# The order of two interleaved streams of steps, written as run lengths instead of computed from weights

## The chip, the core and the metric

One core of a Trainium2 chip runs the whole program. The metric is the device time in microseconds (us) of one execution; for the kernel before it is the median of three executions. Five engines work side by side, each through its own queue and strictly in the queue's order: TensorE (PE; its weight loads are shown as PEld), VectorE (DVE), ScalarE (ACT), GpSimd (POOL) and SyncE (SP), which issues most of the transfers. They meet only at semaphores: an instruction waits until a count is reached, and all that stands behind it in its queue waits with it.

## What is computed

Two layers over 2048 tokens of width 128, in float32:

```
xn = layernorm(x);  x = x + attention(xn) + moe64(xn)
xn = layernorm(x);  x = x + mamba(xn) + moe16(xn)
```

`attention` has 16 heads of width 8 with rotary positions, a causal band of 64 keys with a softmax of its own, and a second softmax over every 64th key. `moe64` has 64 experts of width 64 (top 6 out of 4 of 8 groups) and one shared expert. `mamba` runs two state blocks in a row. Each is an input projection, a causal convolution over 4 taps, a selective scan over the sequence with 16 states per channel (256 channels), a gate, an output projection and a two-layer MLP, with an RMS norm after it; a last RMS norm closes the two. `moe16` mixes 16 square expert matrices by a router's softmax (top 6).

## The kernel before

The tokens are worked through in four chunks of 512, and each chunk in tiles of 128. Everything is written out by hand as steps. A step has a name, a chunk and a count, and a small function of that name on each engine that takes part in it. `run_chunks` walks one list of steps for all engines, and each engine's queue gets the instructions of its own functions in the order of that list. So the list alone decides, engine by engine, what stands ahead of what; the semaphores keep the data right whatever the order.

There are two streams of steps.

- The token stream: `res_T` and `x1` (add layer 0's result), `ln_*` (layer norms), `fr_*` (router of the 16 experts), `qk` and `v` (projections of the next chunk), `ffn` (the 16 experts, one step each), `rt_*` (router of the 64 experts), `att` 0 to 22 (attention, pipelined over three steps), `o_*` (its output), and `moe` 0 to 32 (the shared expert, then 32 pairs of experts).
- The state stream: for each of the two state blocks `m_in` to `m_c` (projections, convolution, step sizes), 17 `scan` steps, then `y_end` to `v_turn` (gate, output, MLP) and `rms_*`; after the second, a third `rms_*` and `final`, which forms the output and stores it.

In a middle chunk (there are three such stretches, `merged(0)` to `merged(2)`) the state stream of chunk c runs beside the rest of the token stream of chunk c, which ends with its `ffn`, followed by attention and `moe` of chunk c + 1. Each stretch has 114 token steps and 89 state steps. The last chunk has 32 token steps (no next chunk) and the same 89 state steps. A first list, `first_chunk`, comes before them.

Before the change, `merge` gives every step a weight from a table, `COST`, and places it on a time line. The state stream starts when the first seven token steps (`end0`) are done and is stretched so that both streams end together; the steps are then sorted by their middles. In the last chunk nothing is stretched, so all token steps stand in the first part and 74 state steps follow alone.

What the steps put on the engines, by line of the kernel before:

- `att`: PE scores (L541, L547, L552), transposes of the probabilities (L477), products with the values (L575, L580); DVE maxima (L1129) and copies of the transposed probabilities (L1146), every fifth step also five small operations that close a tile (L1151 to L1166); ACT exponentials (L876, L880).
- `moe`: PE two products into the experts (L646, L648), one that spreads the routing weights (L655) and one out of them (L631); ACT a tanh (L904); DVE three products (L1261, L1270, L1272). Step 0 is the shared expert (L637, L638, L1267).
- `scan`: POOL the addends (L1593), ACT two decays (L980, L988), DVE two recurrences (L1432, L1436) and the product with a row C (L1445) of the step ahead; PE spreads the row (L767) and sums the products by transposing them (L742).
- `ffn`: PE a product that spreads the gate (L691) and one with the expert (L681); DVE one product (L1356).
- `m_conv`: eight DVE operations (L1367, L1371). `m_dt`: PE L728 and L732. `m_exp`: ACT L951 and L953, DVE L1398 to L1406. `m_soft`: ACT L962, DVE L1412 and L1415. `m_c`: DVE L1380 to L1387. `fr_logit`: PE L667, DVE L1285.
- `final`: PE four transposes, DVE L1485 and L1489, then ACT stores. The ACT queue waits there for DVE.

Transfers are issued by SP in the same order: weights of the expert pairs into a ring of four (`moe`), and rows of B into a ring of four (`m_soft`, `scan`).

Of the kernel before, what the change touches and what calls it, by code (L numbers as in the profile page):

```python
# [51 lines left out]
COST = {  # L52
    "ln_var": 2, "ln_std": 2, "ln_norm": 2.05, "ln_turn": 2, "ln_T": 2, "qk": 3, "v": 2, "att": 4,
    "o_turn": 1, "o_T": 1, "o_out": 0.95, "rt_logit": 2, "rt_top": 0.6, "rt_turn": 1, "rt_T": 1, "moe": 3.2,
    "res_T": 2.99, "x1": 6.2, "fr_logit": 2, "fr_softmax": 3.73, "fr_gate": 2.5, "fr_turn": 2, "fr_T": 2,
    "ffn": 1.62, "ffn_out": 2, "m_turn": 3, "m_T": 3, "m_in": 3, "m_xz": 3, "m_conv": 3, "m_silu": 3,
    "m_b": 3, "m_c": 3, "m_dt": 3, "m_exp": 3, "m_soft": 3, "scan": 3.2, "y_end": 3, "y_copy": 3,
    "y_turn": 3, "y_gate": 3, "m_out": 3, "m_outT": 3, "m_w1": 3, "m_gelu1": 3, "m_w2": 3, "m_gelu2": 3,
    "v_turn": 3, "rms_sum": 3, "rms_squares": 3, "rms_std": 3, "rms_out": 3, "final": 3.15,
}  # L60
# [35 lines left out]
def build(nc, t, out):  # L96
    ctx = ExitStack()
    with ctx:
# [252 lines left out]
        def states(c):  # L351
            out = steps(c, start_m, 0, FIRST) + row(c, "scan", DS + 1) + steps(c, end_m, 0, MIDDLE)
            out += steps(c, "m_turn m_T " + start_m, 1, MIDDLE) + [(name, c, DS + 1 + n, w) for name, c, n, w in row(c, "scan", DS + 1)]
            return out + steps(c, end_m, 1, LAST) + steps(c, rms + " final", LAYERS, LAST)

        def length(steps):
            return sum(step[3] for step in steps)

        def merge(tokens, after, others, stretch=None):

            def timed(steps, done, rate):
                for name, c, k, w in steps:
                    yield done + rate * w / 2, name, c, k
                    done += rate * w
            stretch = stretch or BALANCE * (length(tokens) - after) / length(others)
            return sorted(list(timed(tokens, 0, 1)) + list(timed(others, after, stretch)))

        def merged(c):
            now, following = router(c), start0(c + 1)
            beside = now[:2] + following[:4] + now[2:4] + following[4:6] + now[4:6] + following[6:7] + now[6:] + following[7:]  # L370
            tokens = end0(c) + beside + ffn_steps(c) + layer0(c + 1)
            return merge(tokens, length(end0(c)), states(c))

        def last_chunk(c):
            return merge(end0(c) + router(c) + ffn_steps(c), length(end0(c)), states(c), 1)

        seen = [(name, 0) for name in ("g_stat", "g_std", "g_norm", "g_turn", "g_T", "g_kv", "g_rot")]
        def first_chunk():
            steps = start0(0)
            out = steps[:3]  # L380
            for n, step in enumerate(steps[3:]):
                out += [step] + [(name, 0, k, 0) for name, k in seen[n:n + 1]]
            return out + layer0(0) + [("decay", 0, 0, 0)]
# [1325 lines left out]
```

How the kernel before makes its waits and increments, by code:

```python
            def experts(c, n):  # L418
                if n >= RING:
                    sp.wait_ge(moe_d.sem, moe_d.at(c, 1 + PER * (n - RING + 1)))
                else:
                    sp.wait_ge(moe_d.sem, moe_d.at(c, 0))
                sp.dma_start(ring[:, n % RING], e_dram[:, n]).then_inc(w_in[n % RING].sem, 16)
# [5 lines left out]
            def v(c, half):  # L430
                if half == 0 and c + 1 < CHUNKS:
                    sp.wait_ge(qk_rot.sem, qk_rot.at(c, 16))
                    sp.dma_start(tab[:, :, 0:N(c + 1)], tab_of(c + 1)).then_inc(tab_in.sem, 16)
# [5 lines left out]
            def x1_step(c, _):  # L439
                if c + 1 < CHUNKS:
                    sp.wait_ge(x1_ok.sem, x1_ok.at(c, 1))
                    sp.dma_start(xin[:, 0:T(c + 1), :], tiles_of(t["x"], c + 1)).then_inc(x_in.sem, 16)
# [5 lines left out]
            def m_b(c, l):  # L448
                sp.wait_ge(b_src_ok.sem, b_src_ok.at(c, l + 1))
                sp.dma_start(t["b_rows"][c * LAYERS + l, :, 0:N(c)], b_src[:, 0:N(c)]).then_inc(b_stored.sem, 16)
# [1 line left out]
            def b_load(c, i):  # L452
                sp.wait_ge(dbu_ok.sem, dbu_ok.at(c, 2 * max(i - B_RING + 1, 0)))
                l, s = divmod(i, DS)
                sp.dma_start(b_row[:, i % B_RING, 0:N(c)], t["b_rows"][c * LAYERS + l, s, 0:N(c)].partition_broadcast(P))\
                    .then_inc(b_in[i % B_RING].sem, 16)
# [1 line left out]
            def m_soft(c, l):  # L458
                sp.wait_ge(b_stored.sem, b_stored.at(c, 16 * (l + 1)))
                for s in range(B_RING):
                    b_load(c, l * DS + s)
```

## Time and profile before

| | |
|---|---|
| median of 3 executions | 1685.42 us (1678.89 to 1688.52) |
| the profiled execution | 1679.03 us, its span 1677.2 us |
| span up to chunk 0's `x1` | 229.6 us |
| three middle stretches, `x1` to `x1` | 396.5, 395.9 and 399.6 us |
| last chunk, from its `x1` | 255.6 us |
| mean granted TensorE clock | 0.814 |

The profile is one execution, read from the span's start at 0. A line of the page's first part gives the busy time of each engine over the whole span. The view by stretches cuts the span at chosen times and gives for each stretch its length, then for PE, PEld, DVE, ACT and POOL the busy time with the number of instructions, then the granted TensorE clock as a share of full speed, the mean share in use of the transfer engines, and GB/s. A row of the timeline gives start, duration, engine, line, operation, output and inputs, shapes and count; where its engine had stood idle before it, the end of the row has that time and what ended it.

### The profile page before, as it was taken

What the parts mean: (1) busy time and instruction counts of PE and PEld (TensorE: products, weight loads), DVE (VectorE), ACT (ScalarE), POOL (GpSimd) and SP (SyncE); (2) the same over time, 40 slices, a digit from 0 to 9 for tenths busy, and PEclk for the clock granted to TensorE, in tenths of its full rate; (3) what the DMA queues carried; (4) which work ended last, traced back from release to release, by engine and by line L of the source; (5) the groups of instructions that cost most, each with busy time, mean ns of one, the idle gap of its engine ahead of it and who ended that gap; (6) DMA issues with size and microseconds to landing.
All of it is one profiled execution on the core that took longest, in us unless ns stands there. A gap on an engine that the chain in (4) does not pass through costs nothing. (4 is left out here: it accounts for less than half of the span.)

```text
span 1677.2 us, 17433 instructions
## 1 busy us (share of the span) xinstructions
PE 1250.9 (75%) x5745; PEld 705.0 (42%) x5745; DVE 1243.1 (74%) x2032; ACT 577.6 (34%) x1269; POOL 414.6 (25%) x224
## 2 busy tenths in 40 slices
PE   5999974789867885579957796478976698675364
PEld 2774431347533432246733443234753343233142
DVE  4456759965599776994679975996559977895793
ACT  1332223235533224225433223332553322432431
POOL 3000004710054002740034200571005400251360
PEclk9559986897779997898669998789677999776656
DMA  6001211200012111110012121110001211110110
GB/s 194 3 1 47 71 40 51 75 1 1 5 63 77 47 55 47 48 51 1 1 45 66 56 60 38 55 47 1 2 7 61 82 43 49 41 61 0 47 54 7
DMA packets 49209, 71.44 MB, mean 43 GB/s; under 512 B 7744, under 2 KB 29664, under 8 KB 48992
## 3 DMA queue, kind: packets, MB, share of 16 engines
q1 hardware_dynamic: 47008, 69.28, 13.6%
q10 hardware_dynamic: 2112, 1.05, 0.2%
q8 instruction: 46, 0.75, 0.2%
q14 instruction: 43, 0.35, 0.1%
HBM read 69.00 MB, written 1.31 MB: 42 GB/s over the span
## 5 line engine op out<-in xcount | busy, mean ns | idle before, releaser
L1593 POOL TENSOR_TENSOR dBu<-du,b_row 128x1024 f32<-128x1024 f32 x120 | 298.3, 2486 | 216.0 <-DVE hs L1436 211.0
L980 ACT ACTIVATE pm<-dt,w_a_neg 128x512 f32<-128x512 f32 x128 | 88.5, 692 | 382.2 <-DVE hs L1432 381.9
L767 PE MATMUL pm<-bc_p,w_sel_bc 96*128 96x512 bf16 x128 | 58.4, 456 | 184.7 <-DVE hs L1445 165.1
L1436 DVE TENSOR_TENSOR_SCAN hs<-dA,state,dBu 128x512 f32<-128x512 f32 x128 | 174.7, 1365 | 0.0
L1432 DVE TENSOR_TENSOR_SCAN hs<-pm,state,dBu 128x512 f32<-128x512 f32 x128 | 163.4, 1277 | 5.6 <-POOL dBu L1593 5.3
L742 PE MATMUL pm<-w_ident,hs 128*128 128x128 f32 x1024 | 164.0, 314 | 0.0
L1445 DVE TENSOR_TENSOR hs<-hs,pm 128x1024 f32<-128x1024 f32 x128 | 156.4, 1222 | 5.8 <-PE pm L767 1.4
L742 PEld LDWEIGHTS pm<-w_ident,hs 128*128 128x128 f32 x1024 | 147.5, 164 | 23.4 <-issue 15.6
L904 ACT ACTIVATE rot<-pa 128x512 f32<-128x512 f32 x132 | 78.2, 592 | 221.0 <-PE pa L646 211.1
L1261 DVE SCALAR_TENSOR_TENSOR rot<-rot,pa 128x512 f32<-128x512 f32 x132 | 90.4, 685 | 72.6 <-ACT rot L904 72.4
L631 PE MATMUL pa<-prob,ring 128*128 128x512 f32 x256 | 131.1, 594 | 4.6 <-DVE prob L1272 4.6
L646 PE MATMUL pa<-xn1T,ring 128*128 128x512 f32 x256 | 131.0, 593 | 0.0
L648 PE MATMUL pa<-xn1T,ring 128*128 128x512 f32 x256 | 130.7, 592 | 0.0
L1146 DVE COPY probT<-pa 128x512 f32<-128x512 f32 x80 | 55.0, 688 | 97.7 <-PE pa L477 97.5
L876 ACT ACTIVATE prob<-pa,neg_max 128x128 f32<-128x128 f32 x256 | 90.3, 368 | 100.9 <-DVE neg_max L1129 98.6
L767 PEld LDWEIGHTS pm<-bc_p,w_sel_bc 96*128 96x128 bf16 x128 | 12.9, 101 | 264.7 <-DVE hs L1445 232.6
L1555 POOL TENSOR_TENSOR mr<-ms,root 128x4 f32<-128x4 f32 x12 | 12.1, 1010 | 448.9 <-DVE ms L1470 448.9
L988 ACT ACTIVATE dA<-dt,w_a_neg 128x512 f32<-128x512 f32 x128 | 91.4, 720 | 41.5 <-DVE hs L1436 40.0
L547 PE MATMUL pa<-kT,qT 32*64 32x128 f32 x1024 | 98.7, 350 | 0.0
L681 PE MATMUL pa<-probT,w_expert_w 128*128 128x512 f32 x128 | 79.5, 710 | 23.3 <-DVE probT L1356 23.3
L1270 DVE TENSOR_TENSOR rot<-rot,pa 128x512 f32<-128x512 f32 x128 | 88.0, 687 | 4.4
L1272 DVE TENSOR_TENSOR prob<-rot,pa 128x512 f32<-128x512 f32 x128 | 87.9, 687 | 4.4
(255 smaller groups left out, 2081.5 us busy)
## 6 DMA issues: line engine op xcount, KB each, us to landing
b_row<-b_rows SPq DMA_DIRECT2D x128, 256.0 KB, 3.2
ring<-in_experts SPq DMA_DIRECT2D x128, 192.0 KB, 2.3
tab<-in_tab SPq DMA_DIRECT2D x4, 1024.0 KB, 5.8
xin<-in_x SPq DMA_DIRECT2D x4, 256.0 KB, 2.9
w_expert_w<-in_expert_w SPq DMA_DIRECT2D x1, 1024.0 KB, 7.0
out_y<-fin ACTq DMA_DIRECT2D x4, 256.0 KB, 2.2
w_wq<-in_wq SPq DMA_DIRECT2D x1, 512.0 KB, 4.2
w_wk<-in_wk SPq DMA_DIRECT2D x1, 512.0 KB, 4.5
```

The lines of the kernel that those rows point to most:

```text
L547: last = pe.matmul(bank[half * WINDOW:(half + 1) * WINDOW, g * P:(g + 1) * P], qT[rows, g, q0:q0 + WINDOW], kT[rows, g, q0:q0 + P], start= ...
L631: pe.matmul(pa[:, 3, 0:N(c)], w, hid[:, n % 2, 0:N(c)], start=False, stop=(n == M - 1)).then_inc(moe_d.sem, 1)
L646: pe.matmul(pa[:, 0, 0:N(c)], expert(pair, 0), xT, start=True, stop=True).then_inc(moe_g.sem, 1)
L648: pe.matmul(pa[:, 1, 0:N(c)], expert(pair, 1), xT, start=True, stop=True)
L742: last = pe.matmul(pm[:, 2 + j, k * P:(k + 1) * P], hs[:, i % 3, j, k * P:(k + 1) * P], ident[:, :], is_transpose=True, start=(s == 0 and ...
L876: last = act.activation(prob[:, n % 2, g * P:(g + 1) * P], pa[:, n % 2, g * P:(g + 1) * P], ACT.Exp, bias=neg_max[:, n % 2, g:g + 1], accu ...
L988: act.activation(dA[:, i % 2, 1, 0:N(c)], dt[:, 1, 0:N(c)], ACT.Exp, scale=A_neg[:, l, 1, s:s + 1])\
L1261: dve.scalar_tensor_tensor(up[:, n % 2, 0:N(c)], gate_act[:, n % 2, 0:N(c)], 1.0, pa[:, 0, 0:N(c)], ALU.add, ALU.mult)\
L1432: dve.tensor_tensor_scan(hs[:, i % 3, 0, 0:N(c)], pm[:, 0, 0:N(c)], dBu[:, i % 2, 0, 0:N(c)], state[:, l, 0, s:s + 1], ALU.mult, ALU.add). ...
L1436: dve.tensor_tensor_scan(hs[:, i % 3, 1, 0:N(c)], dA[:, i % 2, 1, 0:N(c)], dBu[:, i % 2, 1, 0:N(c)], state[:, l, 1, s:s + 1], ALU.mult, AL ...
L1445: dve.tensor_tensor(hs[:, i % 3, :, 0:N(c)], hs[:, i % 3, :, 0:N(c)], pm[:, 1, 0:N(c)].unsqueeze(1).to_broadcast([P, HALVES, N(c)]), ALU.m ...
L1593: pool.tensor_tensor(dBu[:, i % 2, :, 0:N(c)], du[:, :, 0:N(c)], b_row[:, i % B_RING, 0:N(c)].unsqueeze(1).to_broadcast([P, HALVES, N(c)]) ...
```

## The change

The table of weights, its three scale factors and the sort go. Two strings take their place, one for the middle chunks and one for the last. "7t 4s 5t" means seven steps of the token stream, then four of the state stream, then five of the token stream. The order inside each stream, the steps, their instructions and the semaphores are the same; only which step of the other stream stands next to which differs. `first_chunk` gives the same order as before.

```diff
-COST = {
...
-FIRST, MIDDLE, LAST = 1, 1.3333, 1
-BALANCE = 1
+MIDDLE = (
+    "7t 4s 5t 1s 2t 3s 5t 2s 1t 1s 1t 1s 2t 1s 1t 1s 1t 1s 1t 1s 1t 1s 1t 1s 4t 1s 2t 1s 2t 2s 1t 2s 1t "
...
+LAST = (
+    "9t 3s 2t 1s 2t 4s 5t 1s 2t 1s 2t 1s 2t 2s 1t 10s 1t 1s 1t 1s 1t 1s 1t 1s 1t 11s 1t 2s 1t 49s"
+)
...
+        def merge(order, **streams):
+
+            out, taken = [], {name: 0 for name in streams}
+            for run in order.split():
+                name, count = run[-1], int(run[:-1])
+                out += streams[name][taken[name]:taken[name] + count]
+                taken[name] += count
+            assert all(taken[name] == len(streams[name]) for name in streams)
+            return out
```

Read as steps, a middle stretch changes like this (t and s mark the streams; before, the two mostly alternate one by one):

```
before  end0, fr_logit | m_in | fr_softmax | m_xz | ln_var | m_conv | ln_std | m_silu | ln_norm ln_turn | m_dt | fr_gate0 | m_exp | fr_gate1 | m_b | ln_T | m_soft | qk0 | m_c | fr_gate2 fr_gate3 | scan0
after   end0 | m_in m_xz m_conv m_silu | fr_logit fr_softmax ln_var ln_std ln_norm | m_dt | ln_turn fr_gate0 | m_exp m_b m_soft | fr_gate1 ln_T qk0 fr_gate2 fr_gate3 | m_c scan0

before  scan15 | ffn11 | scan16 | ffn12 ffn13 ffn14 | y_end | ffn15 ffn_out | y_copy | rt_logit | y_turn | att0 | y_gate
after   scan15 | ffn8 | scan16 | ffn9 ffn10 | y_end | ffn11 to ffn14 | y_copy y_turn | ffn15 ffn_out | y_gate | rt_logit att0

before  att13 | m_T m_in | att14 | m_xz | att15 | m_conv | att16 | m_silu | att17 | m_dt | att18 | m_exp | att19 | m_b | att20 | m_soft | att21 | m_c | att22 | scan17 | o_turn moe0 | scan18
after   m_turn m_T m_in | att13 | m_xz m_conv m_silu | att14 | m_dt | att15 | m_exp m_b m_soft | att16 att17 | m_c scan17 | att18 to att22 | scan18 | o_turn moe0

before  scan20 | moe1 | scan21 | ... | moe13 | scan33 | moe14 | y_end ... | moe32 | final
after   scan19 to scan25 | o_T o_out | scan26 | rt_turn | scan27 | rt_T moe1 | scan28 | ... | scan33 | moe8 | y_end ... | moe27 | final | moe28 to moe32
```

In the last chunk `ffn9` to `ffn15` move behind `scan3`, the last three of them beside the first state block's end; the small router steps and `m_b`, `m_soft` change places ahead of `scan0`.

Three places in VectorE's queue, as the two programs have them; lines of the changed kernel are six lower, and the recurrences stand under the name SCALAR_TENSOR_TENSOR. First, the opening of chunk 1, from the second layer norm (`xn<-x`) to the convolution (`yT`); `lg` is the router, `st` and `mv` the next chunk's layer norm. Before:

```order
L1095 TENSOR_SCALAR xn<-x,mv,rs 128x128 x4
L1285 TENSOR_TENSOR lg<-pa,w_router_b 128x64
L1288 TENSOR_REDUCE lg_max<-lg 128x4
L1290 TENSOR_TENSOR lg<-lg,lg_max 128x64
L1083 BN_STATS st<-xin 128x6 x4
L1085 MEMSET pause 128x1
L1087 BN_AGGR mv<-st 128x2 x4
L1089 TENSOR_SCALAR ve<-mv 128x4
L1367 TENSOR_SCALAR yT<-xi,w_conv_w,w_conv_b 128x512
L1371 SCALAR_TENSOR_TENSOR yT<-xi,w_conv_w,yT 128x512
L1367 TENSOR_SCALAR yT<-xi,w_conv_w,w_conv_b 128x512
L1371 SCALAR_TENSOR_TENSOR yT<-xi,w_conv_w,yT 128x512 x5
```

After:

```order
L1089 TENSOR_SCALAR xn<-x,mv,rs 128x128 x4
L1361 TENSOR_SCALAR yT<-xi,w_conv_w,w_conv_b 128x512
L1365 SCALAR_TENSOR_TENSOR yT<-xi,w_conv_w,yT 128x512
L1361 TENSOR_SCALAR yT<-xi,w_conv_w,w_conv_b 128x512
L1365 SCALAR_TENSOR_TENSOR yT<-xi,w_conv_w,yT 128x512 x5
L1279 TENSOR_TENSOR lg<-pa,w_router_b 128x64
L1282 TENSOR_REDUCE lg_max<-lg 128x4
L1284 TENSOR_TENSOR lg<-lg,lg_max 128x64
L1077 BN_STATS st<-xin 128x6 x4
L1079 MEMSET pause 128x1
L1081 BN_AGGR mv<-st 128x2 x4
L1083 TENSOR_SCALAR ve<-mv 128x4
```

The router's and the next layer norm's first operations move from ahead of the convolution to behind it.

Second, the end of attention of the stretch of chunk 1, second state block: `bc_p` is `m_c`, `probT` and `neg_max` are attention's copies and maxima, `o_loc` to `o_tok` close its last tile, `hs` is a recurrence. Before:

```order
L1142 TENSOR_REDUCE sum_g<-prob 128x16
L1146 COPY probT<-pa 128x512
L1380 CAST bc_p<-pm 96x512
L1382 TENSOR_TENSOR m<-pm,bc_p 96x512
L1384 CAST bc_p<-m 32x512
L1385 CAST bc_p<-m 32x512
L1387 TENSOR_TENSOR bc_p<-m,bc_p 32x512
L1151 RECIPROCAL rsum_l<-sum_l 128x16
L1152 RECIPROCAL rsum_g<-sum_g 128x16
L1156 TENSOR_TENSOR o_loc<-pa,rsum_l 128x128
L1160 TENSOR_TENSOR o_glo<-pa,rsum_g 128x128
L1166 TENSOR_TENSOR o_tok<-o_loc,o_glo 128x128
```

After:

```order
L1378 CAST bc_p<-m 32x512
L1379 CAST bc_p<-m 32x512
L1381 TENSOR_TENSOR bc_p<-m,bc_p 32x512
L1426 SCALAR_TENSOR_TENSOR hs<-pm,state,dBu 128x512
L1430 SCALAR_TENSOR_TENSOR hs<-dA,state,dBu 128x512
L1140 COPY probT<-pa 128x512
L1123 TENSOR_REDUCE neg_max<-pa 128x4
L1140 COPY probT<-pa 128x512
L1123 TENSOR_REDUCE neg_max<-pa 128x16
L1127 TENSOR_TENSOR prob<-pa,neg_max 128x512
L1140 COPY probT<-pa 128x512
L1136 TENSOR_REDUCE sum_g<-prob 128x16
```

`m_c` and the first recurrence moved from behind attention's last copy to ahead of its last four copies.

Third, the scans that follow. Before, one scan step (`hs` and `state`) and one `moe` step (`rot`, `prob`) in turn:

```order
L1432 SCALAR_TENSOR_TENSOR hs<-pm,state,dBu 128x512
L1436 SCALAR_TENSOR_TENSOR hs<-dA,state,dBu 128x512
L1442 TENSOR_REDUCE state<-hs 128x2
L1445 TENSOR_TENSOR hs<-hs,pm 128x1024
L1261 SCALAR_TENSOR_TENSOR rot<-rot,pa 128x512
L1270 TENSOR_TENSOR rot<-rot,pa 128x512
L1272 TENSOR_TENSOR prob<-rot,pa 128x512
L1432 SCALAR_TENSOR_TENSOR hs<-pm,state,dBu 128x512
```

After, from `moe` 0 (`rot`, `prob`) on:

```order
L1255 SCALAR_TENSOR_TENSOR rot<-rot,pa 128x512
L1261 SCALAR_TENSOR_TENSOR prob<-rot,pa 128x512
L1426 SCALAR_TENSOR_TENSOR hs<-pm,state,dBu 128x512
L1430 SCALAR_TENSOR_TENSOR hs<-dA,state,dBu 128x512
L1436 TENSOR_REDUCE state<-hs 128x2
L1439 TENSOR_TENSOR hs<-hs,pm 128x1024
L1426 SCALAR_TENSOR_TENSOR hs<-pm,state,dBu 128x512
```

After `moe` 0 scan steps 19 to 25 follow each other with no `moe` step between; `moe` 1 comes behind scan step 27.

## Rows read from the trace of the kernel before

**Rows 1.** Page, part 1: busy us (share of the span) xinstructions.
```profile
PE 1250.9 (75%) x5745; PEld 705.0 (42%) x5745; DVE 1243.1 (74%) x2032; ACT 577.6 (34%) x1269; POOL 414.6 (25%) x224
```

**Rows 2.** Chunk 1's stretches: length; PE, PEld, DVE, ACT, POOL busy (count); PEclk; DMA; GB/s.
```profile
626.00:672.00 46.00, 23.52 (x46) 9.88 (x45) 31.98 (x87) 17.50 (x23) 12.28 (x9) 0.74 0.16 53
672.00:753.00 81.00, 54.41 (x215) 28.91 (x216) 78.65 (x92) 22.11 (x32) 48.08 (x22) 0.87 0.17 49
753.00:871.00 118.00, 97.16 (x756) 67.75 (x756) 69.72 (x149) 57.90 (x175) 9.35 (x6) 0.74 0.05 15
871.00:957.00 86.00, 62.96 (x246) 32.61 (x246) 83.45 (x104) 28.71 (x45) 33.13 (x14) 0.97 0.19 59
957.00:1018.00 61.00, 59.08 (x162) 26.69 (x161) 44.18 (x72) 17.73 (x40) 2.01 (x2) 1.00 0.18 52
```

**Rows 3.** Timeline, chunk 1's opening: start, duration, instruction, [idle before <-releaser].
```profile
632.60 1.89 PE L667 MATMUL pa<-w_router_w,xn2T 128*128 128x16 f32 x8 [0.77 <-ACT xn2T L817]
...
644.29 3.17 PE L728 MATMUL pm<-xc,dt_w 128*128 128x512 f32 x4
...
650.50 1.45 DVE L1398 TENSOR_SCALAR dt<-pm,w_dtp_b 128x512 f32<-128x512 f32 x2 [5.42 <-ACT dA L951]
```

**Rows 4.** Timeline, the last ffn steps of chunk 1 and y_turn.
```profile
754.23 0.69 DVE L1356 TENSOR_TENSOR probT<-xn2T,pa 128x512 f32<-128x512 f32 x1 [0.54 <-PE pa L691]
...
755.60 0.69 DVE L1356 TENSOR_TENSOR probT<-xn2T,pa 128x512 f32<-128x512 f32 x1 [0.69 <-PE pa L691]
...
761.33 1.09 PE L775 MATMUL pm<-w_ident,dA 128*128 128x128 f32 x8 [0.77 <-ACT dA L817]
```

**Rows 5.** Timeline, the end of attention in chunk 1.
```profile
845.55 1.45 DVE L1398 TENSOR_SCALAR dt<-pm,w_dtp_b 128x512 f32<-128x512 f32 x2 [5.91 <-ACT dA L951]
...
849.32 1.22 DVE L1406 TENSOR_TENSOR dt<-dt,du 128x1024 f32<-128x1024 f32 x1
...
856.07 0.69 DVE L1412 SCALAR_TENSOR_TENSOR dBu<-dA,dBu 128x512 f32<-128x512 f32 x1 [3.00 <-ACT dBu L962]
...
858.13 1.64 DVE L1415 TENSOR_TENSOR dt<-dt,dBu 128x512 f32<-128x512 f32 x1
...
861.01 1.91 PE L580 MATMUL pa<-vg,probT 128*128 128x32 f32 x8 [5.62 <-DVE probT L1146]
...
864.16 2.71 DVE L1387 TENSOR_TENSOR bc_p<-m,bc_p 32x512 bf16<-32x512 f32 x1
...
868.17 1.11 PE L477 MATMUL pa<-w_ident,o_tok 128*128 128x128 f32 x4 [5.25 <-DVE o_tok L1166]
868.38 1.28 DVE L1432 TENSOR_TENSOR_SCAN hs<-pm,state,dBu 128x512 f32<-128x512 f32 x1 [0.27 <-issue]
```

**Rows 6.** Timeline, two scan-moe pairs, then two moe steps beside nothing.
```profile
897.90 1.28 DVE L1432 TENSOR_TENSOR_SCAN hs<-pm,state,dBu 128x512 f32<-128x512 f32 x1
...
903.62 1.28 DVE L1432 TENSOR_TENSOR_SCAN hs<-pm,state,dBu 128x512 f32<-128x512 f32 x1
...
998.86 1.02 PE L646 MATMUL pa<-xn1T,ring 128*128 128x512 f32 x2
...
1001.65 1.02 PE L646 MATMUL pa<-xn1T,ring 128*128 128x512 f32 x2
```

**Rows 7.** Timeline, the border between chunks 1 and 2.
```profile
1017.03 1.13 PE L631 MATMUL pa<-prob,ring 128*128 128x512 f32 x2 [1.22 <-DVE prob L1272]
...
1020.62 0.60 ACT L817 ACTIVATE oT<-pa 128x512 f32<-128x512 f32 x1 [6.11 <-DVE fin L1489]
```

**Rows 8.** Timeline at half clock: two products of moe 0, two of an ffn step.
```profile
869.08 1.91 PE L637 MATMUL pa<-xn1T,w_sg_w 128*128 128x512 f32 x2
...
1464.14 2.08 PE L681 MATMUL pa<-probT,w_expert_w 128*128 128x512 f32 x2 [0.34 <-DVE probT L1356]
```

**Rows 9.** Stretch of the last chunk with scan steps alone, columns as in rows 2.
```profile
1583.00:1642.00 59.00, 33.02 (x127) 24.19 (x127) 58.45 (x64) 20.48 (x29) 32.95 (x14) 0.50 0.16 49
```

**Rows 10.** Groups by line and form: ScalarE's table load at L939.
```profile
L939 ACT ACT_TABLE_LOAD x8 | 10.3, 1283 | 0.1
```

More of the change, by code:

```diff
@@ L50 @@
 LOADS = PAIRS // PER
-COST = {
[L53 to L60, printed above, removed]
-FIRST, MIDDLE, LAST = 1, 1.3333, 1
-BALANCE = 1
+MIDDLE = (
[4 rows of a table added]
+)
+LAST = (
+    "9t 3s 2t 1s 2t 4s 5t 1s 2t 1s 2t 1s 2t 2s 1t 10s 1t 1s 1t 1s 1t 1s 1t 1s 1t 11s 1t 2s 1t 49s"
+)
 ATT = HPG + 1
@@ L313, in build, with steps @@
         e_dram = t["experts"].rearrange("(n q) p w f -> p n q w f", q=PER)
-        def steps(c, names, k=0, scale=1.0):
-            return [(name, c, k, scale * COST[name] * N(c) / CHUNK) for name in names.split()]
+        def steps(c, names, k=0):
+            return [(name, c, k) for name in names.split()]
         def row(c, name, count):
-            return [(name, c, n, COST[name] * N(c) / CHUNK) for n in range(count)]
+            return [(name, c, n) for n in range(count)]
         norm = "ln_var ln_std ln_norm ln_turn ln_T"
@@ L351, in states @@
         def states(c):
[L352 to L366, printed above, removed]
+            out = steps(c, start_m, 0) + row(c, "scan", DS + 1) + steps(c, end_m, 0) + steps(c, "m_turn m_T " + start_m, 1)
+            return out + [(name, c, DS + 1 + n) for name, c, n in row(c, "scan", DS + 1)] + steps(c, end_m, 1) + steps(c, rms + " final", LAYERS)
+        def merge(order, **streams):
[6 more added lines that the diff above has]
+            return out
         def merged(c):
@@ L370, in merged @@
             beside = now[:2] + following[:4] + now[2:4] + following[4:6] + now[4:6] + following[6:7] + now[6:] + following[7:]
-            tokens = end0(c) + beside + ffn_steps(c) + layer0(c + 1)
-            return merge(tokens, length(end0(c)), states(c))
+            return merge(MIDDLE, t=end0(c) + beside + ffn_steps(c) + layer0(c + 1), s=states(c))
         def last_chunk(c):
-            return merge(end0(c) + router(c) + ffn_steps(c), length(end0(c)), states(c), 1)
+            return merge(LAST, t=end0(c) + router(c) + ffn_steps(c), s=states(c))
         seen = [(name, 0) for name in ("g_stat", "g_std", "g_norm", "g_turn", "g_T", "g_kv", "g_rot")]
         def first_chunk():
[L379 to L383, printed above, removed]
+            begin = start0(0)
+            out = begin[:3]
+            for n, step in enumerate(begin[3:]):
+                out += [step] + [(name, 0, k) for name, k in seen[n:n + 1]]
+            return out + layer0(0) + [("decay", 0, 0)]
         def qk_bank(c, p):
@@ L393, in go @@
                     engine[name](c, k)
-            for name, c, k, _ in first_chunk():
+            for name, c, k in first_chunk():
                 go(name, c, k)
             for chunk in range(CHUNKS - 1):
-                for _, name, c, k in merged(chunk):
+                for name, c, k in merged(chunk):
                     go(name, c, k)
-            for _, name, c, k in last_chunk(CHUNKS - 1):
+            for name, c, k in last_chunk(CHUNKS - 1):
                 go(name, c, k)
```

3 rows, old and new, of the table MIDDLE are left out of this document.

## The prediction

> **What bounds the kernel now.** No engine is busy throughout: TensorE is busy for 75% of the span, VectorE for 74% [rows 1]. So I read the view by stretches over one middle chunk (chunk 1, 395.9 us from `x1` to `x1`), looking in each stretch for the engine whose busy time fills it [rows 2].
>
> 1. Opening (626 to 672): nobody fills it; VectorE stands for 46.0 - 32.0 = 14.0 us.
> 2. First scans beside `qk` and `ffn` (672 to 753): VectorE, 78.65 of 81.
> 3. Attention beside the state block's middle (753 to 871): TensorE most, 97.16 of 118, with 21 us of stands.
> 4. Second scans beside `moe` (871 to 957): VectorE, 83.45 of 86.
> 5. `moe` beside the state block's end (957 to 1018): TensorE, 59.08 of 61.
>
> Neither engine's work changes. Only two things can change the time: stands in stretches 1 and 3, and which steps share a stretch that VectorE fills (there a neighbour costs its VectorE time) or one that TensorE fills (there it costs its TensorE time).
>
> **The change part by part**, for one middle chunk; there are three.
>
> *Opening.* The router's 1.89 us on TensorE stands ahead of the input projection [rows 3]; now it stands behind it, and the convolution starts that much earlier, so at least -1.9. The next chunk's transposes also go from ahead of `m_dt` to behind it, and the norm and the first gate step fill the time in which VectorE waits for `m_dt`, 5.42 us [rows 3]. With the head start and the whole wait gone it is -7.3. All of that work still has to be done on VectorE; the norm's own round trip through GpSimd is now uncovered, and `qk0`, later, may make VectorE wait for TensorE. I take the middle, **-4.6**.
>
> *End of the first scans.* Three more `ffn` steps come after the last scan. Beside scans one costs its 0.69 us on VectorE, alone one per 1.37 us (754.23 to 755.60) [rows 4]: 3 x 0.68 = +2.0. Against it, `y_copy` no longer queues behind `ffn_out` on ScalarE, so TensorE's 0.77 us wait before `y_turn` goes [rows 4]. **+1.3**, between +0.3 (the copy's place ahead of attention's table loads counts too) and +2.0.
>
> *End of attention.* TensorE stands 5.62 and 5.25 us because VectorE does `m_soft` and `m_c` in front of attention's last operations [rows 5]. The change brings `m_soft` forward by five attention steps, `m_c` and the first recurrence (two of 1.28 us, rows of the same kind) ahead of the last five. Those two stands go, and the recurrence is done inside the stretch: -10.9 - 2.5 = -13.4. In return VectorE now works in two long blocks: `m_exp` (845.55 to 850.54, 5.0) with `m_soft` (856.07 to 859.77, 3.7), 8.7 us, and `m_c` (from about 860.9 to 866.87, 6.0) with the recurrence (2.5), 8.5 us [rows 5]. TensorE, which has 97.16 / 23 = 4.2 us of work per attention step in this stretch [rows 2], can go on for about a step and a half, 6.3 us, before it needs the next copy: +2.4 and +2.2. The input projection now waits directly for ScalarE's copy, +0.8, and the last attention steps run with nothing beside them, which I put at +1 (both estimates, each about one short operation and its handover). Together **-7**. The other end is 0: if new stands take all of it.
>
> ScalarE also loads its tables 60 times instead of 68, a load taking 1.283 us [rows 10]: 10.3 us in the whole program on an engine that is busy for 34% [rows 1]. I count nothing beyond the stands above. (The Trainium skill, ScalarE: Activation LUTs, section on what ACT_TABLE_LOAD costs, adds a drain of about 1.38 us to the same 1.283; by it, all of them on the path would be worth 21 us instead of 10. The row agrees on the load; its group shows only 0.1 us of idle time in all before eight loads, and nothing like a drain.)
>
> *Second scans and `moe`.* A scan-`moe` pair takes 903.62 - 897.90 = 5.72 us, a `moe` step with TensorE to itself 1001.65 - 998.86 = 2.79 [rows 6], a scan alone 58.45 / 16 = 3.65 us of VectorE [rows 9]. Before, 15 `moe` steps lie beside scans and 18 behind them; now 9 and 24. Six steps leave at 5.72 - 3.65 = 2.07 us and arrive at 2.79: 6 x 0.72 = **+4.3**. The transfers move with their steps, and SyncE's prefetch distance, four pairs and four rows of B, is unchanged; no cost.
>
> Then the clock. Scans alone ran at a granted 0.50 [rows 9]; beside `moe` it is 0.97 [rows 2]. After seven bare scans `moe` 1 meets TensorE at 1.2 GHz. Two passes of a product then take 1.91 us instead of 1.02 [rows 6, 8]; a pair's 62.96 / 15 = 4.2 us on TensorE [rows 2] become about 7.9, over the pair's 5.72 by 2.2. I count about one such pair, **+2**, since the second scans of the chunk before reach the high level within a few dense steps; the ends are 0 and 8 pairs.
>
> *Border.* The last `moe` products end at 1018.15, but ScalarE's copy for `res_T` starts at 1020.62, having stood 6.11 us for VectorE in `final` [rows 7]. Now five `moe` steps follow `final`, so 2.4 us go; the four transposes move into a stretch that TensorE fills (four such take 1.11 us at the low clock [rows 5], about half at the high one): **-1.8**.
>
> Sum: -4.6 + 1.3 - 7 + 4.3 + 2 - 1.8 = -5.8 per middle chunk, -17.4 for three.
>
> *Last chunk.* Two `ffn` steps fewer lie between scans (2 x 0.69 = -1.4). One now stands ahead of `y_turn`: a product pair takes 2.08 us at the low clock [rows 8], some 1.5 more than the copy it overlaps, and `m_c` comes behind one more wait for `ffn`, +1.4. **+1.5**, from -1.4 to +3.
>
> In all -15.9: from the profiled execution's own 1679.0 (its span 1677.2 and 1.8 around it, which stay) to 1663.1, and from the median, which stands 6.4 above it, to **1669.5**.
>
> **The rivals.**
>
> *Attention takes nothing.* If TensorE's clock in this stretch (0.74 [rows 2]) falls further and makes the new stands as long as the old, the term of -7 is 0 and the sum +1.2 per chunk: +3.6 + 1.5 = +5.1, 1691. For it: TensorE is the slower partner there whenever its clock is low. Against: the two stands named are VectorE's doing, and their causes do move away.
>
> *All the stands go.* Opening -7.3, attention -13.4: -14.9 per chunk, -44.7 + 1.5 = -43, 1642. For it: VectorE has time left in both stretches. Against: two blocks of about 9 us.
>
> *The low clock lasts.* The place is `moe` 1 to 8 behind the bare scans, the price 2.2 us per pair. It decides from 15.9 / (3 x 2.2) = 2.4 pairs beyond the one counted: with six pairs in all, 6 x 2.2 - 2 = +11.2 per chunk, +33.6 - 15.9 = +18, 1703; slower. For it: the pairs themselves leave TensorE waiting for VectorE, and it ran the 59 us of bare scans at 0.50 [rows 9]. Against: in the same pairs of the kernel before the clock did rise to full and stayed. (The Trainium skill, TensorE: Matmul & The Clock Gate, part 1, says that the half clock is the default and that activity releases it. By that rule the bare scans cost the clock, as the trace's 0.50 agrees, and dense `moe` work gives it back; how soon it does so here, no row shows.)
>
> That the change does nothing is ruled out: the three places of the queues differ.
>
> **How the numbers follow.** Forecast 0.47, attention takes nothing 0.20, all stands go 0.16, low clock 0.14, anything else 0.03. The predicted time is the forecast's, 1669.5. The range runs from the case in which all stands go, 1642, to five pairs at the low clock (+4 x 3 x 2.2 = +26.4 on 1669.5, so 1696). Half a per cent is 8.4 us, about what a measurement of this kernel can tell from no change (the three executions before spread over 9.6). The forecast is faster by that, with some of its own spread (0.05) inside; all stands go is faster; attention takes nothing is within it, or slower with the low clock beside it (0.03): faster 0.59, same 0.23, slower 0.18.
>
> **What would show it.** In a middle chunk: the first recurrence (L1426) starts about 41.5 us after `x1`, where the opening was 46 [rows 2]; attention's last transposes wait under 3 us, and scan 18 follows some 7 us earlier than its place would have been; scans 19 to 25 are 3.7 us apart and the pairs behind them 5.7 to 8; the stretch from `y_end` to the last `moe` is about 78 us instead of 61; ScalarE's wait before `res_T` is gone; `x1` to `x1` is about 390 us. The prediction is wrong if the end of attention still shows stands of 5 us, if several pairs take 8 us, or if the last chunk moves by more than 4 us.

## Result and profile after

The changed kernel takes 1632.59 us (median of 4 executions), against 1685.91 of before in the same comparison: a ratio of **0.967, 95% interval 0.960 to 0.974**. Measured once more in more rounds it was 0.966 (0.960 to 0.972). Both ratios leave out executions more than 1.5% above the fastest of the same kernel, one here and two there; the medians of all give 0.968 and 0.971. The forecast was 1669.5 with a range from 1642 to 1696: the direction was right, the size was not, and the time lies outside the range. 16 us were forecast, 53 came.

The page of the profile after, part 1 (as in [rows 1]):

```profile
PE 1242.3 (77%) x5723; PEld 698.0 (43%) x5745; DVE 1238.9 (77%) x2032; ACT 568.1 (35%) x1261; POOL 411.9 (25%) x224
```

The busy times are within 1% of those before [rows 1], apart from ScalarE, which has 60 table loads instead of 68. Over the whole span the time came out of idle stretches, as the prediction had it, and the mean granted clock is 0.811 after 0.814. In attention it came out of TensorE's clock too; the second scans, where VectorE is the busy one, run at a lower clock than before.

Chunk 1 after, `x1` at 608.9, cut at about the same events as [rows 2] (columns as there):

```profile
609.00:650.00 41.00, 20.77 (x44) 8.70 (x44) 32.51 (x88) 16.10 (x22) 11.51 (x9) 0.69 0.19 59
650.00:728.00 78.00, 53.42 (x207) 28.09 (x208) 76.33 (x89) 22.00 (x32) 48.09 (x22) 0.83 0.16 51
728.00:833.00 105.00, 92.72 (x759) 62.53 (x757) 69.69 (x150) 55.66 (x174) 11.43 (x7) 0.80 0.06 19
833.00:906.00 73.00, 52.97 (x206) 31.15 (x209) 71.49 (x88) 25.11 (x38) 30.70 (x13) 0.81 0.16 49
906.00:986.00 80.00, 76.89 (x204) 34.31 (x206) 58.47 (x92) 21.30 (x46) 2.01 (x2) 1.00 0.20 58
```

The attention stretch went from 118 to 105 us with the same number of products (759 against 756); its granted clock rose from 0.74 to 0.80. The second scans are shorter and the `moe` tail longer, 80 us instead of 61, which is the trade that the prediction described.

The attention stretch has to be cut once more, at the transposes of `xl` (814.63 before), which in both orders come after the same 13 attention steps. Windows of before, from the first scores to there and from there to scan 18:

```profile
762.25:814.63 52.38, 49.38 (x446) 35.69 (x443) 30.23 (x88) 28.53 (x109) 1.02 (x1) 0.75 0.01 2
814.63:873.40 58.77, 41.42 (x279) 27.91 (x277) 38.02 (x60) 28.10 (x66) 10.69 (x6) 0.67 0.09 28
```

After:

```profile
740.28:785.10 44.82, 42.09 (x447) 30.65 (x446) 28.20 (x86) 29.27 (x109) 1.02 (x1) 0.88 0.01 1
785.10:833.30 48.20, 38.35 (x271) 26.33 (x269) 35.23 (x57) 24.74 (x63) 10.41 (x6) 0.68 0.12 40
```

I call these the first and the second part of attention. The second part lost 10.6 us at an unchanged clock: idle time of TensorE fell from 17.4 to 9.9 us (length less busy time), and 3.1 us of its work now lie elsewhere (271 products instead of 279). The first part, which the prediction took as unchanged, lost 7.6 us, and there it is TensorE's busy time that fell, 49.38 to 42.09 for the same products, with the clock up from 0.75 to 0.88.

How the first part begins, on TensorE before:

```profile
763.91 1.09 PE L547 MATMUL pa<-kT,qT 32*64 32x128 f32 x16
767.31 0.39 PE L541 MATMUL pa<-w_maskb,w_identb 128*128 128x512 bf16 x1 [2.32 <-ACT prob L876]
767.63 1.97 PE L547 MATMUL pa<-kT,qT 32*64 32x128 f32 x16
...
770.44 3.62 PE L781 MATMUL pm<-yT,w_out_w 128*128 128x512 f32 x4
```

After:

```profile
741.93 1.09 PE L541 MATMUL pa<-kT,qT 32*64 32x128 f32 x16
742.95 1.98 PE L775 MATMUL pm<-yT,w_out_w 128*128 128x512 f32 x4
745.34 0.39 PE L535 MATMUL pa<-w_maskb,w_identb 128*128 128x512 bf16 x1 [0.41 <-ACT prob L870]
745.65 1.09 PE L541 MATMUL pa<-kT,qT 32*64 32x128 f32 x16
```

Before, TensorE stood 2.32 us for ScalarE's first exponentials; behind the stand the same scores took 1.97 instead of 1.09, and `m_out` 3.62: the clock had fallen to its lower level, 1.2 of 2.4 GHz. Windows of before, right behind the stand and after that:

```profile
767.70:774.40 6.70, 6.70 (x26) 3.58 (x25) 2.41 (x9) 3.27 (x17) 0.00 (x0) 0.50 0.00 0
774.50:791.50 17.00, 16.85 (x192) 11.99 (x192) 9.22 (x28) 11.14 (x32) 0.00 (x0) 1.00 0.01 2
```

After, `m_out` lies in that place, the stand is 0.41 and the scores behind it still take 1.09.

The end of attention after, VectorE's first operation of `m_exp`, its `m_c` and first recurrence, and TensorE's two long stands:

```profile
802.21 1.41 DVE L1392 TENSOR_SCALAR dt<-pm,w_dtp_b 128x512 f32<-128x512 f32 x2 [2.30 <-ACT dA L945]
...
811.84 1.11 PE L471 MATMUL pa<-w_ident,prob 128*128 128x128 f32 x4 [5.35 <-DVE probT L1140]
...
820.03 0.42 DVE L1379 CAST bc_p<-m 32x512 bf16<-32x512 f32 x1
820.48 0.68 DVE L1381 TENSOR_TENSOR bc_p<-m,bc_p 32x512 bf16<-32x512 f32 x1
821.19 1.28 DVE L1426 TENSOR_TENSOR_SCAN hs<-pm,state,dBu 128x512 f32<-128x512 f32 x1
...
824.29 1.12 PE L471 MATMUL pa<-w_ident,prob 128*128 128x128 f32 x4 [2.34 <-DVE probT L1140]
```

They stand for 5.62 and 5.25 of [rows 5]. One stand of 5 us is still there, now behind `m_exp` and `m_soft`.

The scans and the border after:

```profile
864.01 1.28 DVE L1426 TENSOR_TENSOR_SCAN hs<-pm,state,dBu 128x512 f32<-128x512 f32 x1
...
867.69 1.28 DVE L1426 TENSOR_TENSOR_SCAN hs<-pm,state,dBu 128x512 f32<-128x512 f32 x1
...
873.40 1.28 DVE L1426 TENSOR_TENSOR_SCAN hs<-pm,state,dBu 128x512 f32<-128x512 f32 x1
...
985.14 1.13 PE L625 MATMUL pa<-prob,ring 128*128 128x512 f32 x2 [0.92 <-DVE prob L1266]
986.30 0.60 ACT L811 ACTIVATE oT<-pa 128x512 f32<-128x512 f32 x1 [3.38 <-PE pa L625]
```

Bare scans are 3.67 us apart, the first pair with a `moe` step is 5.71, as short as in [rows 6], and so are the next three (the last spacing, 8.25, has two `moe` steps in it); and the copy for `res_T` starts right behind the last product, not 2.4 us later as in [rows 7].

### The profile page after: what moved, and what is told of

It reads as the page before. It is cut to its first block, busy times and chain, and to the rows that moved or that the text cites. A ratio compares the mean times of both kernels' runs of the same rounds, so it can differ in the third digit from the quotient of the medians.

```text
span 1619.5 us, 17403 instructions
## 1 busy us (share of the span) xinstructions
PE 1242.3 (77%) x5723; PEld 698.0 (43%) x5745; DVE 1238.9 (77%) x2032; ACT 568.1 (35%) x1261; POOL 411.9 (25%) x224
## 4 chain that ended last, share of the span: by engine, by line
PE 40%; DVE 35%; issue 14%; ACT 6%; POOL 2%; DVEq 1%; POOLq 0%; ACTq 0%
DVE hs L1430 9%; DVE hs L1426 6%; PE pa L640 6%; PE pa L625 5%; PE pa L642 5%; PE pa L541 3%; PE pa L471 3%; PE pa L675 2%; ACT prob L870 2%; PE pm L703 2%; PE pa L569 2%; DVE yT L1365 1%; DVE rot L1255 1%; DVE hs L1439 1%; PE pm L736 1%
## 5 line engine op out<-in xcount | busy, mean ns | idle before, releaser
L761 PE MATMUL pm<-bc_p,w_sel_bc 96*128 96x512 bf16 x128 | 62.7, 490 | 193.7 <-DVE hs L1439 157.1
L736 PE MATMUL pm<-w_ident,hs 128*128 128x128 f32 x1024 | 177.5, 332 | 0.0
L736 PEld LDWEIGHTS pm<-w_ident,hs 128*128 128x128 f32 x1024 | 159.5, 175 | 28.3 <-issue 22.0
L1544 POOL TENSOR_TENSOR rs<-ve,root 128x4 f32<-128x4 f32 x8 | 8.1, 1009 | 326.9 <-DVE ve L1083 325.8
```

The source lines that it names most:

```text
L736: last = pe.matmul(pm[:, 2 + j, k * P:(k + 1) * P], hs[:, i % 3, j, k * P:(k + 1) * P], ident[:, :], is_transpose=True, start=(s == 0 and ...
```

## Experiments

The order before can be written as run lengths too, so each block of steps can be moved by itself. Six runs take one block each from the changed order into the kernel before; two put a block back in the changed kernel; the rest test reasons. In the diffs, `-` is the kernel that the run starts from.

**Opening** (up to `scan0`):

```diff
-    8t 1s 1t 1s 1t 1s 1t 1s 2t 1s 1t 1s 1t 1s 1t 1s 1t 1s 2t 1s ...
+    7t 4s 5t 1s 2t 3s 5t 2s ...
```

> The kernel before, with the changed order only from the chunk's start to scan 8 (middle chunks). Prediction: the opening gives 4.6 us per chunk, -13.8 in all, a ratio of 0.992. The traces of before and after give 5.1 (first recurrence 42.3 us after x1 instead of 47.4): -15.3, 0.991. Rival: the gain of the opening is lost again, since TensorE then meets attention at the same low clock; x1 to x1 stays at 396 and the ratio is 1.00.

Measured: **0.9875** (0.984 to 0.991). In chunk 1 the first recurrence starts 41.2 us after `x1`, against 46.2, and `x1` to `x1` is 392.4 against 395.8. The gain stays; the rival falls. The ratio is a little better than both forecasts; in the trace the third chunk gained 10 us, 6 of them in attention's first part, whose order is unchanged here.

**First part of attention** (`y_copy` to `rms_out`, about one attention step earlier):

```diff
-    ... 2t 1s 1t 1s 1t 1s 1t 1s 2t 1s 1t 1s 1t 1s 2t 1s ...
+    ... 2s 2t 1s 2t 1s 1t 1s 1t 1s 2t 1s 1t 1s 2t 1s ...
```

> The kernel before, with only the steps from y_copy to rms_out of the middle chunks in the new places (about one attention step earlier; TensorE then has m_out to do where it stood 2.32 us for ScalarE's first exponentials). The prediction counted this part at nothing but the 0.77 us before y_turn: ratio 0.999, first half of attention 52 us as before. Theory of the filled stand: without that stand TensorE's clock is not lost early in attention, the first half takes about 45 us instead of 52.4; -7.6 x 3 = -23, a ratio of 0.986. Rival: the shorter first half of the changed kernel comes from what happens earlier (the scans' end moved behind ffn), then this run is like before, 52 us.

Measured: **0.9945** (0.991 to 0.998). The first part takes 52.2, 49.0 and 52.1 us in the three chunks, against 54.2, 52.4 and 55.6: 2 to 3.5 us less, not 7.6. The block does give time, as the prediction had not allowed, but alone less than in the changed kernel.

**Second part of attention** (`m_turn` to `scan18`):

```diff
-    ... 1s 1t 2s 2t 1s 1t 1s 1t 1s 1t 1s 1t 1s 1t 1s 1t 1s 1t 1s 1t 1s 2t 1s ...
+    ... 3s 1t 3s 2t 1s 1t 3s 2t 2s 5t 1s ...
```

> The kernel before, with only the steps from m_turn to scan 18 of the middle chunks in the new places (m_soft and m_c ahead of the last attention steps). Prediction: -7 per chunk, -21, a ratio of 0.9875. The traces of before and after give 10.6 from m_turn to scan 18: -31.8, 0.981. Rival: this gain depends on the clock that the first half hands over; then less than half of it, -3.5 per chunk, 0.994.

Measured: **0.9856** (0.983 to 0.988). The second part takes 48.5 us in each chunk, against 58.6 to 59.1, at the same clock (0.68), while the first part stays at 54. So it doesn't depend on the clock handed over. From scan 18 to `x1` it is 151.1 instead of 148.6: 2.5 us come back, because work of `moe` and `o_out` that TensorE used to do ahead of scan 18 now lies behind it. Net that is -7.8 per chunk, the -7 of the prediction.

**Second scans and `moe`** (`scan19` to `final`):

```diff
-    ... 2t 1s 2t 1s 1t 1s 1t 1s 1t 1s 1t 1s 1t 1s 1t 1s 1t 1s 1t 1s ... 1t 1s 1t 1s
+    ... 2t 7s 2t 1s 1t 1s 2t 1s 1t 1s 1t 1s 1t 1s ... 2t 1s 2t 1s 5t
```

> The kernel before, with only the steps from scan 19 to final of the middle chunks in the new places (seven scans beside nothing, nine moe steps beside scans instead of 15, final ahead of the last five moe steps). Prediction: +4.3 for six moe steps, +2 for the half clock, -1.8 at the border: +4.5 per chunk, +13.5, a ratio of 1.008. The traces of before and after give +5.7 per chunk from scan 18 to x1: +17, 1.010. Rival: the loss belongs only to the earlier start of the scans; in this order alone scan 18 waits less and the ratio is 1.00.

Measured: **1.014** (1.0115 to 1.0165). From scan 18 to `x1` it is 153.8 us instead of 148.6, +5.2: this block loses time, as forecast. Three times 5.2 are 0.9%; the rest of the ratio, some 8 us, lies in stretches whose order is that of before.

**End of the first scans** and **last chunk**:

```diff
-    ... 1t 1s 2t 1s 2t 1s 2t 1s 2t 1s 2t 1s 2t 1s 1t 1s 3t 1s ...
+    ... 4t 1s 2t 1s 2t 2s 1t 2s 1t 1s 1t 1s 2t 1s ...
```

> The kernel before, with only scan 9 to y_end of the middle chunks in the new places (three more ffn steps behind the last scan). Prediction: +2.0 per chunk for the ffn steps, +6, a ratio of 1.0036. The traces of before and after give +0.3 from the first recurrence to the first scores of attention: 1.0005. Rival: the longer row of ffn steps hands attention a high clock, so that its first half takes about 25 us instead of 30 to 35 up to v_turn; then -6 per chunk, 0.990.

```diff
-    8t 1s 1t 1s 1t 1s 1t 1s 1t 1s 1t 1s 2t 1s 2t 1s 2t 1s 1t 1s 2t 1s 2t 1s 2t 1s 2t 1s 2t 1s 2t 74s
+    9t 3s 2t 1s 2t 4s 5t 1s 2t 1s 2t 1s 2t 2s 1t 10s 1t 1s 1t 1s 1t 1s 1t 1s 1t 11s 1t 2s 1t 49s
```

> The kernel before with only the last chunk's order changed. Prediction: +1.5 us, a ratio of 1.001; the traces of before and after give -2.8 from x1 of the last chunk to the end, 0.998. x1 of the last chunk to the end is 254.0 in the trace before and 251.2 in that after.

Measured: 1.0001 (0.998 to 1.002) and 0.9948 (0.992 to 0.998). The first is nothing, and the first part of attention stays at 54 us. In the second the last chunk takes 252.6 us in the trace instead of 255.6; its last recurrence of the first block comes 1.9 us earlier. The rest of that ratio, some 5 us, lies in no stretch whose order differs; I leave it open.

The six ratios multiply to 0.976, the whole change gives 0.966 to 0.967. One per cent is missing, so I put single blocks back. (A part of it may be no more than the difference between programs: the time up to the first `x1`, whose order no run changes, is 224.7 to 235.4 us in their traces.)

**Changed kernel, second scans and `moe` as before:**

```diff
-    ... 2t 7s 2t 1s 1t 1s 2t 1s 1t 1s ... 2t 1s 2t 1s 5t
+    ... 4t 1s 2t 1s 1t 1s 1t 1s 1t 1s ... 1t 1s 1t 1s
```

> The changed kernel, with scan 19 to final of the middle chunks back in the places of before (15 moe steps beside scans). Prediction: the changed part costs 4.5 per chunk, so -13.5 against the changed kernel (1632.6), 1619, a ratio of 0.960. From scan 18 to x1 the trace after has 154.3 us, the run with the end of attention alone had 151.1 with the old places: -3.2 per chunk, 1623, 0.963. Rival: the old places need the second scans to be late; with scan 18 at 224 the pairs wait for moe 1, and nothing is won, 0.967.

Measured: **0.9585** (0.955 to 0.962), 1614.2 us against 1632.6. From scan 18 to `x1`: 151.1 us in every chunk, against 154.4. The block that was forecast to cost time does cost it in the changed kernel as well, and this version is the fastest so far; its interval just touches that of the changed kernel, and the 3.3 us per chunk in the traces are the firmer ground.

**Changed kernel, first part of attention as before:**

```diff
-    ... 2s 2t 1s 2t 1s 1t 1s 1t 1s 2t 1s ...
+    ... 2t 1s 2t 1s 1t 1s 1t 1s 1t 1s 2t 1s ...
```

> The changed kernel, with y_copy to rms_out of the middle chunks back in the places of before. Prediction: this part is worth 0.77 per chunk, ratio 0.968. Theory that the parts add up: +3 per chunk as that part alone gave, +9, 0.972. Theory of the kept clock: only with m_soft and m_c already forward is the high clock that the first half keeps not lost again in the second; from the first scores to scan 18 it is then 102.8 as with the end of attention alone, instead of 93.0: +9.8 per chunk, +29, 0.984.

Measured: **0.9832** (0.980 to 0.987), and 102.5 us from the first scores to scan 18. The number is that of the last theory, but its reason is wrong: the second part is 48.4 us, as in the changed kernel. All of the 9.3 us are in the first part, 54.1 against the 44.8 of the first trace. So the first part's gain is large here and small in the kernel before, and it isn't the second part that decides.

**The stand filled with useless work.** If the clock is what the first part gains, then products that fill the 2.32 us should gain as well, though nothing is reordered:

```diff
+                if c and n == 1:
+                    for _ in range(2):
+                        pe.matmul(pm[:, 3, 0:N(c)], ident[:, :], xn1T[:, WINDOW:WINDOW + N(c)], start=True, stop=True)
                 if n + 1 < S:
                     scores(c, n + 1)
```

> The changed kernel with y_copy to rms_out of the middle chunks back in the places of before (0.9832 as it was run), and with two products of 128x512 added on TensorE, their result unused, just where TensorE stands 2.32 us for ScalarE's first exponentials. Theory of the kept clock: with the stand filled, TensorE's clock stays high over the first attention steps although it has 2 us more to do; from the first scores to scan 18 it is 93 to 97 us instead of 102.5, -5 to -9 per chunk, a ratio of 0.968 to 0.975. Theory that the order of the other engines' work (table loads, y_gate ahead of the first maxima) does it: 102.5 to 104.5, a ratio of 0.983 to 0.987.

Measured: **0.9778** (0.9745 to 0.981), against 0.9832 (0.980 to 0.987) without the products. The two intervals just overlap, and the trace is of the fastest of six executions, so the stretches have to decide. TensorE at the start of attention in that run, the added products on the first line:

```profile
744.38 1.98 PE L585 MATMUL pm<-xn1T,w_ident 128*128 128x512 f32 x4
746.77 0.39 PE L535 MATMUL pa<-w_maskb,w_identb 128*128 128x512 bf16 x1 [0.41 <-ACT prob L873]
747.09 1.09 PE L541 MATMUL pa<-kT,qT 32*64 32x128 f32 x16
748.11 0.66 PE L471 MATMUL pa<-w_ident,prob 128*128 128x128 f32 x4
748.60 1.88 PE L778 MATMUL pm<-yT,w_out_w 128*128 128x512 f32 x4
```

Windows of the first part, chunk 1, of the run with that block back (no added products):

```profile
750.35:804.41 54.06, 49.75 (x446) 36.35 (x443) 30.06 (x88) 28.46 (x109) 1.02 (x1) 0.72 0.00 1
```

In it the clock falls during the stand:

```profile
753.60:760.30 6.70, 4.89 (x23) 3.25 (x24) 3.33 (x6) 3.24 (x17) 0.00 (x0) 0.50 0.00 0
```

The first part with the added products, chunks 0 and 1, and the start of chunk 1's:

```profile
357.61:406.75 49.14, 48.05 (x451) 34.74 (x448) 30.25 (x88) 28.46 (x109) 1.02 (x1) 0.80 0.01 2
...
741.71:793.43 51.72, 49.55 (x450) 35.66 (x447) 30.12 (x88) 28.50 (x109) 1.02 (x1) 0.77 0.01 1
...
741.71:769.20 27.49, 26.75 (x280) 17.78 (x277) 16.80 (x45) 18.64 (x60) 0.00 (x0) 1.00 0.01 1
```

Two microseconds of work more, and less time in each chunk: 49.1, 51.7 and 51.5 us against 54.1, 54.1 and 53.4. After the filled wait the scores take 1.09 us and `m_out` 1.88, and in all three chunks the clock first falls 26 us or more behind the first scores. So the clock is a cause by itself. It is not all: this run ends between the two theories.

**Both parts of attention in the kernel before** (`y_copy` to `scan18`, the diffs of the two single runs together):

> The kernel before, with y_copy to scan 18 of the middle chunks in the new places: both halves of attention. If the two parts add up as they were alone (0.9945 and 0.9856): 0.980. Prediction: -7 and -0.77 per chunk, 0.986. Theory of the kept clock, by which the second part saves what the first would lose again: 93 us from the first scores to scan 18 as in the changed kernel, instead of 111 to 115, of which 2.5 come back behind it; -17 per chunk, -51, a ratio of 0.970.

Measured: 0.9717 (0.967 to 0.976). From the first scores to scan 18: 100.5, 96.4 and 97.3 us. The second part is 48.2 to 48.4 as in every run with that block, the first 52.2, 48.2 and 49.0, much as in the run of that block alone. The parts add up in the trace, and my theory of one saving what the other would lose falls there. The traced execution, 1646.5 us, is the slowest of six, though (the fastest took 1624.2), and the ratio lies nearer to the theory's 0.970 than to the sum's 0.980; what the faster ones do differently no trace shows. What is left is a first part that comes out differently from chunk to chunk. In this run's first chunk, and in two of the run with that block alone, the clock still fell 8 us behind the first scores, although the stand is gone. So the stand is not the only thing that it falls behind.

**The changed kernel again:**

> The changed kernel once more, in more rounds, as the measure for the parts. By its first measurement: 0.967. If the parts run alone add up: 0.9875, 0.9945, 0.9856, 1.014, 1.0001 and 0.9948 leave -2.4% together, 0.976. If the two parts of attention help each other as in the run of both (0.9717 instead of 0.980): 0.968. x1 to x1 of the middle chunks 379 where the clock falls as in its first trace, 383 to 386 where it falls earlier in attention.

Measured: **0.966** (0.960 to 0.972), single executions from 1610 to 1641. Windows of the first part in its chunks 0, 1 and 2:

```profile
357.85:409.11 51.26, 50.85 (x446) 37.96 (x445) 28.38 (x86) 29.29 (x109) 1.02 (x1) 0.71 0.01 1
...
743.03:792.14 49.11, 48.22 (x446) 35.66 (x446) 28.38 (x86) 29.33 (x109) 1.02 (x1) 0.76 0.01 1
...
1126.31:1171.14 44.83, 42.08 (x447) 30.65 (x446) 28.20 (x86) 29.29 (x109) 1.02 (x1) 0.88 0.01 2
```

This shows where the size comes from. The same steps in the same order take 51.3, 49.1 and 44.8 us as the granted clock is 0.71, 0.76 and 0.88: VectorE's and ScalarE's busy times hardly move, TensorE's goes from 50.85 to 42.08. In the profile first shown all three chunks had 44.8. At a clock of 0.71 to 0.72 the old order takes 54.2, the new one 51.3 to 52.2: the order alone, without the clock, is worth 2 to 3 us (the stand of 2.32), the clock up to 6.5 more.

The same first parts of chunks 0 and 2, cut where the clock falls:

```profile
357.85:379.10 21.25, 20.84 (x225) 13.87 (x224) 12.45 (x36) 17.52 (x52) 0.00 (x0) 1.00 0.01 2
379.20:409.11 29.91, 29.91 (x223) 24.09 (x221) 15.93 (x50) 11.67 (x58) 1.02 (x1) 0.50 0.01 1
...
1126.31:1160.70 34.39, 32.61 (x380) 23.18 (x379) 22.07 (x63) 25.25 (x88) 1.02 (x1) 1.00 0.01 2
1160.90:1171.14 10.24, 9.37 (x67) 7.46 (x67) 5.93 (x24) 3.83 (x22) 0.00 (x0) 0.50 0.01 2
```

The high clock lasts 21 us in one and 34 in the other, and that is the difference. No wait in the stretch ends it sooner: TensorE stood 0.4 us ahead of the early fall (21.25 less 20.84) and 1.8 ahead of the late one. What does end it stays open.

**Stands at the end of attention filled, too**, on the version with `moe` beside the scans:

```diff
+                if c and n in (16, 18):
+                    for _ in range(4 if n == 16 else 2):
+                        pe.matmul(pm[:, 3, 0:N(c)], ident[:, :], xn1T[:, WINDOW:WINDOW + N(c)], start=True, stop=True)
                 if 1 <= n <= S:
                     turn(c, n - 1)
```

> The changed kernel with scan 19 to final back in the places of before (0.9585 as it was run), and with added products of 128x512 on TensorE, their result unused, where it stands in the end of attention: four in the stand of 5.35 us behind m_exp and m_soft, two in that of 2.34 us behind m_c and the first recurrence. Theory of the kept clock: the last 22 us of attention, 20 of them TensorE work at the half clock in the trace of the changed kernel, run at the high one; -3 to -6 per chunk, a ratio of 0.948 to 0.953. Rival: the clock falls all the same, the products take 1.9 us each and overrun the stands by some 3 us; +2 to +4 per chunk, 0.962 to 0.966.

Measured: 0.9555 (0.952 to 0.959), within the interval of the version without the products. Windows of the second part, chunks 0 and 1:

```profile
409.15:455.39 46.24, 40.52 (x283) 25.38 (x281) 33.64 (x57) 24.95 (x63) 10.41 (x6) 0.80 0.12 41
...
782.53:830.84 48.31, 42.17 (x283) 26.49 (x281) 33.94 (x58) 24.85 (x63) 10.41 (x6) 0.78 0.13 40
```

And two of the rows in them, the second pair of added products and what follows, in chunk 1:

```profile
819.05 3.62 PE L588 MATMUL pm<-xn1T,w_ident 128*128 128x512 f32 x4
824.06 0.66 PE L472 MATMUL pa<-w_ident,prob 128*128 128x128 f32 x4 [0.22 <-DVE probT L1144]
```

The clock of the second part rises from 0.68 to 0.78 or 0.80, and the time is 46.2 to 48.3 us instead of 48.2 to 48.6. Little comes of it: in chunk 1 the second pair still ran at the low clock, 3.62 instead of 1.98 (2.55 in the other two), and behind the stands VectorE, not TensorE, is what is waited for.

## Why the prediction was too small

Per middle chunk, in chunk 1 of the two first traces (us); that of the changed kernel is the fastest of its four executions:

| Step | predicted | measured |
|---|---|---|
| opening | -4.6 | -5.0 (first recurrence 46.2 to 41.2 after `x1`) |
| end of the first scans | +1.3 | +0.3 (first scores 136.1 to 131.4) |
| attention, first part | 0 | **-7.6** (52.4 to 44.8) |
| attention, second part | -7 | -10.6 (58.8 to 48.2) |
| scans, `moe` and half clock | +4.3 + 2 | +8.2 (144.8 to 153.0), 2.1 of it handed on by the row above |
| border | -1.8 | -2.4 (3.8 to 1.4) |
| sum | -5.8 | -17.1 |

The last chunk was -2.7 instead of +1.5. Chunks 0 and 2 went from 396.5 and 399.6 to 378.8 and 379.0.

**The step that failed** is the first part of attention, which the prediction put at nothing. It listed, for the end of the first scans, only the 0.77 us ahead of `y_turn`, and looked at attention from 845 on. It said that only stands and the choice of neighbours can change the time. It read [rows 2] for the whole stretch, clock 0.74, and let that clock stay or, in a rival, fall; the wait of 2.32 us at 767.31 and the low clock behind it stood in the trace and weren't priced. The runs put 2 to 3 us on the order of this part, most of it that wait, and up to 6.5 on how long TensorE holds the high clock. A part of the second is due to the wait: with products put into it, and nothing else changed, the low clock right behind it is gone and the first parts are 1.9 to 4.9 us shorter. The rest is the later fall, 21 to 34 us behind the first scores in the same order, and why it comes sooner or later stays open. This step accounts for 7.6 of the 11.3 us that were missed in this chunk. It was 9.4, 7.6 and 10.8 in the three chunks of this trace, and 2.9, 3.3 and 10.8 in the trace of the second measurement, so the size of the gain is in part the luck of an execution: 6.5 us in each of three chunks are 19, and executions of the changed kernel go from 1610 to 1647. It fits, too, that the block alone gives 0.5% and its removal from the changed kernel costs 1.6%.

The Trainium skill (TensorE: Matmul & The Clock Gate, the part on HAM oscillation) describes a loop whose waits cost it the high clock again and again, and advises loops that keep TensorE busy. The trace agrees for the wait of 2.32 us: the scores behind it take 1.97 us, behind the filled one 1.09. It doesn't for the later fall, ahead of which TensorE had stood 0.4 us in 21. The prediction drew on the same page only against the change, for the bare scans, and not for a wait that the change takes away.

**The end of attention** was right in its net sum and wrong in its pieces. -10.6 with 2.1 to 2.5 given back is about -8.3, against -7. But a stand of 5.35 us is there, where the block of `m_exp` and `m_soft` was priced at +2.4; by the prediction's own mark (stands of 5 us) this step is wrong. TensorE had 4.3 us of work when that block began (802.21 to 806.49, where its stand starts), not the 6.3 of the sum. Against that, `m_c` takes 3.0 us and not the 6.0 taken from [rows 5]: those six were slowed by GpSimd beside them (below).

**Right:** the opening, the border, and the sum of the trade of six `moe` steps, though not its pieces. In the run with the second part alone, scan 18 to the last `moe` takes 146.8 us, in the changed kernel 153.0: +6.2, against 4.3 + 2. But there is no slow pair behind the bare scans, 867.69 to 873.40 being 5.71, so the +2 for the half clock should have been 0; and the tail from `y_end` grew by 18.7 us (61.1 to 79.8) where six steps of 2.79 make 16.7.

**The rivals.** "Attention takes nothing" and "the low clock lasts" are false by the rows above. "All the stands go" gave 1642, nearer to the time, but not by its mechanism: a stand of 5.35 and one of 2.34 are still there.

**The last chunk** was put at +1.5 for a wait behind the last `ffn`; the two `ffn` steps fewer between scans gave their 1.4 or a little more, and the wait did not show: by its last recurrence the chunk is 4.4 us ahead (217.9 to 213.5 after `x1`), 1.7 of which go again behind it. What the alone-run's ratio of 0.9948 has beyond its 3 us stays open. Open as well is why the first part of attention comes out at one clock or another in chunks of the same order; in runs with the old opening, 48.2 to 52.2, I have not seen its best value, 44.8, but six chunks are few.
